# Reordering the run-out of a recurrent layer, its wide units and the first query loads in a four-layer kernel

### What does this kernel compute?

```python
x = _L0_xattn_ref(x, ctx_2048, mask_BxS2_bf1, ...)
x = _L1_xattn_ref(x, ctx_2048, 0, ...)
x = _L2_xattn_ref(x, ctx_2048, mask_Bx1xSxS2_ff0, ...)
x = _L3_xattn_ref(x, ctx_2048, ctx_2048, ...)
...
# layer 1, the recurrence and what follows it
s_new = a + w_l[..., None] * s
...
x = x + y * g @ Wo.T
xc = _ln(x, ln2_w, ln2_b)
...
rr = jax.nn.sigmoid(xr2 @ fWr.T)
kk = jnp.square(jax.nn.relu(xk2 @ fWk.T))
x = x + rr * (kk @ fWv.T)
...
# layer 2
scores = jnp.einsum('bkgld,bksd->bkgls', q, k) * scale
scores = scores + encoder_attention_mask[:, :, None, :, :]
attn = jax.nn.softmax(scores, axis=-1)
```

### What does the change do?

In layer 0 the first batch's query parts are written to DRAM ahead of the key spreads, and ScalarE issues the four query spreads. In the recurrent layer's batches 0 to 2 the late units rotate over four banks, each waiting for the copy three units back, and ScalarE copies the second late unit ahead of the square root. Behind the last batch the second batch's queries are projected after a transposition and copied after it is fetched, late units 5 to 8 lie one by one between slots -13 to -7, VectorE takes the first slots' maxima behind the channel mixing, GpSimd clears the value tiles earlier, and layer 2's units begin in slot -1 instead of -2.

```diff
             keep_keys0(sp, 0)
+            keep_queries0(sp, 0)
             sp.wait_ge(ones0_ready, 1)
             spread_keys0(sp, 0)
-            keep_queries0(sp, 0)
-            sp.wait_ge(zeros0_ready, len(q_rows0))
-            spread_queries0(sp, 0)
             spread0(sp, 1)
...
                 fetch_x(1, J0)
+                act.wait_ge(zeros0_ready, len(q_rows0))
+                spread_queries0(act, 0)
                 fetch_a(1, O1)
...
-        FIRST_UNIT = -2
-        IN_TAIL = -9
+        FIRST_UNIT = -1
+        IN_TAIL = -6
...
-            def late_bank(n):
+            def late_bank(b, n):
+                if b < B - 1:
+                    return (S0, S1, J0, J1)[n % 4]
                 return (S0, S1)[n % 2] if n < 4 else (J1, O1)[n % 2]
...
-                        if n >= 2:
+                        if b < B - 1 and n in (2, 3):
+                            pe.wait_ge(ahead_copied, u0 + 1 + IN_SCAN)
+                            pe.wait_ge(kv_ready, DIM1)
+                        elif b < B - 1 and n >= 4:
+                            pe.wait_ge(ahead_copied, u - 3)
+                        elif n >= 2:
                             pe.wait_ge(ahead_copied, u - 1)
...
                         second_batch()
                         flip_xc(2)
+                        second_queries(1)
                         pe.wait_ge(ahead_copied, LATE0 + 4)
                         slot(-13)
+                        ahead_late(5)
+                        project_fk(2)
                         slot(-12)
-                        project_fk(2)
                         project_fr(2)
-                        ahead_late(5)
                         slot(-11)
+                        slot(-10)
                         project_fv(2)
+                        slot(-9)
                         ahead_late(6)
-                        slot(-10)
-                        for n in range(7, LATE):
-                            ahead_late(n)
+                        slot(-8)
+                        ahead_late(7)
+                        slot(-7)
+                        ahead_late(8)
...
+                    if following != 2:
+                        late(1)
                     act.wait_ge(gvar_ready, 1)
                     act.activation(root, var, ACT.Sqrt).then_inc(groot_ready, 1)
-                    late(1)
                     if following == 2:
+                        late(1)
...
+                        pool.wait_ge(yg_ready, 1)
+                        clear_values2(pool)
                         root_of_tail(2)
-                        clear_values2(pool)
...
                         normalise_xc(b, 2)
-                        slot(-13)
                         mix_channels(2)
-                        slot(-12)
-                        slot(-11)
-                        slot(-10)
+                        for at in range(-LEAD2, IN_TAIL):
+                            slot(at)
```

More of the change, by code:

```diff
@@ L1523, in second_batch @@
                     keys_of(1)
-                    queries_of(1)
-                return slot, finish, second_batch
+                return slot, finish, second_batch, queries_of
             def pe_program(pe):
-                slot, finish, _ = pe_slots(pe)
+                slot, finish = pe_slots(pe)[0:2]
                 for at in range(IN_TAIL, LAST):
@@ L1597, in second_batch @@
                     keys2_act(act, J0, 1, 2)
-                    queries2_act(act, J0, 1, 2)
                 return slot, finish, second_batch
@@ L1910, in ahead_late @@
                         u = u0 + 1 + IN_SCAN + n
-                        if n >= 2:
+                        if b < B - 1 and n in (2, 3):
[4 more added lines that the diff above has]
+                        elif n >= 2:
                             pe.wait_ge(ahead_copied, u - 1)
-                        project_ahead(pe, late_bank(n), u)
+                        project_ahead(pe, late_bank(b, n), u)
                     project_ahead(pe, O1, u0)
@@ L2040, in main @@
                         pe.wait_ge(loaded["w2"], 16 * 5)
-                        slot, _, second_batch = slots2["pe"](pe)
+                        slot, _, second_batch, second_queries = slots2["pe"](pe)
                         keys2_pe(pe, J1, 0)
@@ L2109, in late @@
                     def late(n):
-                        copy_ahead(act, late_bank(n), u0 + 1 + IN_SCAN + n)
+                        copy_ahead(act, late_bank(b, n), u0 + 1 + IN_SCAN + n)
                     copy_ahead(act, O1, u0)
@@ L2197, in main @@
                         fetch_xc(b, 2)
+                        queries2_act(act, J0, 1, 2)
                         slot(-13)
+                        late(5)
                         slot(-12)
                         square_relu(2)
+                        slot(-11)
                         sigmoid_r(2)
-                        late(5)
-                        slot(-11)
+                        slot(-10)
                         fetch_fv(2)
+                        slot(-9)
                         late(6)
-                        slot(-10)
-                        for n in range(7, LATE):
-                            late(n)
+                        slot(-8)
+                        late(7)
+                        slot(-7)
+                        late(8)
                     else:
```

### What did one profiled run look like?

How to read it: one execution, slowest core, us unless ns; L and a number is a source line. 1 busy time by engine, 2 the same in 40 slices (tenths; PEclk the granted TensorE clock), 3 DMA queues, 4 the chain that set the end, 5 groups by cost and what they waited for, 6 DMA issues and landing times.

```text
span 1255.3 us, 17672 instructions
## 1 busy us (share of the span) xinstructions
PE 1188.2 (95%) x5928; PEld 836.3 (67%) x5936; DVE 793.9 (63%) x2357; ACT 536.3 (43%) x1233; POOL 215.9 (17%) x430
## 2 busy tenths in 40 slices
PE   5989899999897899999997999999999999999998
PEld 3566554656464444444435888888888888888787
DVE  4646376868585577778755666666656666666520
ACT  3355533435354255455553434343434344343332
POOL 3240152424245101020111000000000000000000
PEclk9999999999999799999999999999999999999999
DMA  7769032021116465254249230302112121400000
GB/s 230 178 167 269 18 117 84 34 76 41 69 43 195 140 198 155 85 166 141 77 151 311 101 127 8 113 23 99 37 60 75 46 90 31 171 1 2 1 9 26
DMA packets 95033, 124.42 MB, mean 99 GB/s; under 512 B 7264, under 2 KB 72960, under 8 KB 92704
## 3 DMA queue, kind: packets, MB, share of 16 engines
q1 hardware_dynamic: 94320, 123.00, 30.7%
q10 hardware_dynamic: 624, 0.30, 0.1%
HBM read 79.33 MB, written 43.65 MB: 98 GB/s over the span
## 4 chain that ended last, share of the span: by engine, by line
PE 84%; DVE 4%; ACT 3%; DMA 3%; issue 2%; POOL 2%; SPq 1%; ACTq 1%; POOLq 0%; DVEq 0%
PE J L2524 9%; PE J L2544 9%; PE TT L2532 9%; PE OO L1109 5%; PE OO L1112 5%; PE TT L2508 4%; PE S L2498 4%; PE OO L2498 4%; PE J L1112 3%; PE J L323 2%; PE J L1376 2%; PE OO L2765 2%; PE S L1348 2%; PE TT L323 2%; PE J L1109 2%
## 5 line engine op out<-in xcount | busy, mean ns | idle before, releaser
L2602 ACT ACTIVATE PT<-TT 128x512 f32<-128x512 f32 x128 | 76.4, 597 | 280.2 <-PE TT L2508 280.2
L2637 POOL COPY On<-probs 128x8 f32<-128x8 f32 x128 | 29.0, 227 | 470.2 <-DVE probs L2672 440.9
L2683 DVE TENSOR_SCALAR QK<-J,cols 128x256 f32<-128x256 f32 x126 | 61.0, 484 | 68.6 <-PE J L2524 68.6
L2672 DVE TENSOR_SCALAR probs<-probs,inv 128x257 f32<-128x257 f32 x256 | 79.0, 351 | 4.5
L2508 PE MATMUL TT<-ident,probs 128*128 128x128 f32 x512 | 76.9, 273 | 2.6 <-DVE probs L2672 2.6
L1112 PE MATMUL OO<-ctxT,weights_a 128*128 128x512 f32 x144 | 70.2, 610 | 5.8 <-SPq L307 3.4
L2508 PEld LDWEIGHTS TT<-ident,probs 128*128 128x128 f32 x512 | 63.8, 141 | 16.4 <-DVE probs L2672 3.8
L2678 DVE COPY km<-TT 128x256 f32<-128x256 f32 x128 | 54.2, 423 | 30.8 <-PE TT L2532 30.5
L2386 DVE TENSOR_TENSOR_SCAN early<-km,early 128x256 f32<-128x256 f32 x64 | 64.3, 1044 | 10.9 <-ACT early L2151 10.1
L1109 PE MATMUL OO<-weights_a,ctxT 128*128 128x512 f32 x136 | 67.8, 621 | 3.4 <-SPq L307 2.9
L2544 PE MATMUL J<-early,km 128*128 128x256 f32 x256 | 65.8, 379 | 0.3 <-DVE km L2678 0.3
(11 more groups left out here) (423 smaller groups left out, 2623.6 us busy)
## 6 DMA issues: line engine op xcount, KB each, us to landing
wide_keys<-weights_a SPq DMA_DIRECT2D x43, 256.0 KB, 2.1
wide_values<-weights_a SPq DMA_DIRECT2D x40, 256.0 KB, 2.0
weights_a<-wide_keys SPq DMA_DIRECT2D x16, 512.0 KB, 7.1
weights_a<-wide_values SPq DMA_DIRECT2D x16, 512.0 KB, 8.6
early<-wide_keys SPq DMA_DIRECT2D x16, 512.0 KB, 8.3
early<-wide_values SPq DMA_DIRECT2D x16, 512.0 KB, 8.8
query_parts<-weights_a SPq DMA_DIRECT2D x32, 192.0 KB, 2.9
weights_a<-in_L_xattn_wv SPq DMA_DIRECT2D x2, 2048.0 KB, 9.6
```

Of the source, the lines that this page charges most:

```text
L2602: act.activation(PT[:, n % 2, :], T0[:, :], ACT.Copy).then_inc(pt3_ready, 1)
L2672: ins = dve.tensor_scalar(P_[n % 2][:, qt, :], P_[n % 2][:, qt, :], inv[:, qt, n % 32:n % 32 + 1], None, ALU.mult)
```

### What were the times without the change?

| what | before |
|---|---|
| median of 3 runs | 1255.22 us (1253.77 to 1258.47) |
| the profiled execution | 1257.14 us |
| its span | 1255.3 us |
| TensorE busy | 1188.2 us, 95% |
| VectorE busy | 793.9 us, 63% |
| ScalarE busy | 536.3 us, 43% |
| granted TensorE clock, 404 to 424 us | 0.83 |
| the same, 424 to 434 us | 0.75 |
| the same, 434 to 441 us | 0.62 |
| TensorE busy in 424 to 434 us | 6.87 of 10 us |
| first score fill of layer 0 begins | 32.11 us |

### What was expected?

The prediction took the run-out to be bound by TensorE's waits, half clock and VectorE's maxima, and the batch ends by a ScalarE copy. Savings 7 + 2.5 + 0.5 = 10 us gave 1245.5, stated as 1246, range 1241 to 1252.

### Did it help?

Run time stayed within half a per cent, down by 0.49%.

| | before | after |
|---|---|---|
| median | 1257.34 us (1253.77 to 1261.02, 9 runs) | 1250.69 us (1247.41 to 1255.18, 9 runs) |
| ratio | | 0.9951, 95% interval 0.9931 to 0.9970 |
| the profiled execution | 1257.14 us | 1248.04 us |
| its span | 1255.3 us | 1246.2 us |

Side by side the change saves 0.49% (0.30 to 0.69), some 6 us, where 9 to 10 were forecast.

A forecast was written before the change was run, and what follows sets the result against it.

The forecast's parts named there:

- 7 from the run-out: Behind the last batch: 9 us gained by earlier scores, 1.8 given back inside the attention, 7 us saved.
- 2.5 from the batch ends: At three batch ends: four banks and the copy ahead of the root end the last copy earlier, 2.5 us in all.
- 0.5 from the start: At the start: queries land earlier, but VectorE's second-batch split until 32.38 and ScalarE's blocked issuing limit it; 0.5 us allowed.
- Several steps of the forecast up to the first unit: Run-out: mixing about 1.7 us earlier, full clock saves some 2 more, 2 MB load issued near 420, landing near 428.
- The step that VectorE would run through the 13 slots in 1.4 us each: Run-out: units 5 to 8 and three projections lie between score fills, so VectorE runs through 13 slots of 1.4 us.
- about 427: Run-out: counting 13 slots of 1.4 us from 406.3, the last slot before the scores is reached at about 427.
- scores begin about 432: End of the run-out: after the last slot's unit and its 2 MB load, scores begin about 432 instead of 440.92.
- 1.8 us for one unit more inside the attention: Layer 2's attention, taken as TensorE-bound: one more unit lies inside it and gives back 1.8 of the 9 us.
- ScalarE's last copy ends 0.9 us earlier at each of three ends: Batch ends: the last copy ends some 0.9 us earlier, where VectorE's chain takes over; 2.5 us in all.
- The step that the queries land about 4 us earlier: At the start, the queries land about 4 us earlier; only 0.5 us of gain was allowed.
- ScalarE was blocked on issuing: At the start: ScalarE, blocked on issuing, delays the second batch's split; in the slower case, chance 0.04, this costs 3 us.

### Why was the prediction right in direction and in range, and too large in size?

The measured saving is 6 us: 4 from the batch ends and about 2, by the traces, from the run-out (the work behind the recurrent layer's last batch, up to layer 2's first transposed scores). Three terms were forecast, in all 10 us: 7 from the run-out, 2.5 from the batch ends, 0.5 from the start. That the time still fell into the range 1241 to 1252 us, at 1250.69, is partly luck: the run-out missed its term by 5 us, and the batch ends gave 1.5 more than theirs. (10 us off the 1255.22 us measured before are 1245.2, not the 1245.5 of the sum; nothing hangs on it.)

**The main cause.** The reordered run-out would have paid what was forecast, but moving layer 2's first unit (a 128x512 tile of work done ahead for layer 3) from slot -2 to -1 also moved its store, which had held back 1.4 MB of spread reads in SyncE's program. These reads now run ahead of the 24 KB of score maxima, which take 10.5 us in place of 3.1, and TensorE stands 5.37 us before its first scores. With the reads held behind the maxima by one wait, and nothing else different, TensorE's wait is gone and the kernel takes 0.9913 of the time before (0.9893 to 0.9933) in place of 0.9951; the run-out and the attention behind it together shrink by 7.61 us in place of 2.05. With the first unit put back into slot -2, all else as changed, the wait was gone too (0.9918, 0.9893 to 0.9943). With the run-out's part alone in the kernel before, the wait was there (4.41 us) and the kernel took 0.9981 (0.9964 to 0.9999).

**The run-out.** Several steps of the forecast up to the first unit held: the mixing started earlier, the projection at 3.78 us took 1.89, and the 2 MB load landed in time, 7.7 us after its issue. The step that VectorE would run through the 13 slots in 1.4 us each did not hold. Where a unit or a projection (1.7 us) lies between two slots' fills (0.44 us), VectorE waits for TensorE, six times and 4.4 us in all (after, timeline, the longest of the six):

```profile
402.07 0.42 DVE L1668 CUSTOM_DVE_ANT_0 mask_b<-S,early 128x256 f32<-128x256 f32 x1 [1.00 <-PE S L1348]
```

The unit of the last slot still began at 422.31, which in the old trace's time (5.4 us later, as its run-out opened at 392.80 instead of 387.40) is 427.7, against "about 427". That agreement is luck: 13 slots of 1.4 us from 406.3 end at 424.5, not at 427, and the slots themselves began at 405.0 in that time and took longer. The step that cost the forecast its size is the next, that scores follow the unit at once ("scores begin about 432"): they began at 430.84, 436.2 in the old time. The forecast asked when the load of the weights would land, and not when the maxima would, though these are the other transfer that the first scores wait for, nor what else would start earlier once the unit had moved.

**What was given back.** The forecast gave back 1.8 us for one unit more inside the attention. With the reads held, so without the DMA wait, it measured 0.79 (layer 2 234.82 us against 234.03), because the added unit of slot 62 partly fills gaps: two waits there of 0.20 and 1.55 us before became one of 0.74. The other 1.84 of the 2.63 us that layer 2 lengthened are the slow clock behind the wait: the first three slots of scores take 10.84 us there (430.84 to 441.68), and 9.01 both before and with the reads held. From 431 to 441 us the granted clock was 0.79 of full speed after the change (table of windows), where the first ten microseconds of scores had 1.00 both before and with the reads held:

```profile
431.00:441.00 10.00, 10.00 (x37) 5.23 (x36) 7.64 (x29) 4.31 (x5) 0.00 (x0) 0.79 0.14 54
```

The columns are the stretch, its length, the busy time of TensorE, its weight loads, VectorE, ScalarE and GpSimd, then granted clock, DMA share and GB/s. The clock had gone to half, 1.2 of 2.4 GHz, by the unit before the wait (3.16 us where one at full clock takes 1.88), after a stretch in which TensorE only did score fills at VectorE's pace. The Trainium skill, "TensorE: Matmul & The Clock Gate", Part 1, says that the default state is throttled and activity releases it. The trace agrees: the first unit behind the wait still takes 3.18 us, the next 1.96.

**The batch ends.** The forecast was that ScalarE's last copy ends 0.9 us earlier at each of three ends, where VectorE's chain takes over. The mechanism was right, its size too small: with the four banks and the earlier copy alone in the kernel before, each end gained 1.3 to 1.4 us, 4.0 in all. Before, ScalarE's last copy ended at 329.70 and VectorE's chain at 328.42, so the copy had 1.3 us to move before VectorE took over, and it is not the end either. The chain of waits of the kernel before (critical view) goes on through the last store's issue and SyncE's part of the meeting:

```profile
329.01 0.69 ACT weights_a L1125
329.71 0.02 issue
329.72 0.36 SPq L1146
...
330.22 0.23 SPq L306
...
331.16 0.70 DVE QT L2316
```

With that part alone the copy moved by 1.4 us within its batch, and the store's issue and the meeting as far. VectorE's own end came 0.2 us behind the copy's, and the issue of 0.36 us hides it. In the changed kernel the third meeting was 0.4 us shorter still; why is not known.

**The start.** Half a microsecond was allowed. The step that the queries land about 4 us earlier failed: they landed 0.9 us earlier. The write of their parts was issued at 17.18 instead of 23.12, and ScalarE's spreads went out at 23.01 instead of 26.61, but then they took until 31.2 while SyncE issued the key spreads of the batch's two halves (21.87 to 27.2) and then more query spreads; whether those held them up was not tried. The second batch's split ended at 34.44 instead of 32.38, but hardly because ScalarE was blocked on issuing, as forecast. The tile that ScalarE copies next came late from TensorE (timeline, before and after):

```profile
19.48 3.65 PE L1109 MATMUL J<-early,ctxT 128*128 128x512 f32 x4 [2.81 <-DMA early<-in_L_xattn_wv]
22.96 0.60 PE L315 MATMUL OO<-ident,xn 128*128 128x128 f32 x4
```

```profile
20.81 3.75 PE L1109 MATMUL J<-early,ctxT 128*128 128x512 f32 x4 [4.59 <-DMA early<-in_L_xattn_wv]
24.36 1.06 PE L315 MATMUL OO<-ident,xn 128*128 128x128 f32 x4
25.00 0.60 ACTq L571 DMA_DIRECT2D km<-query_parts  x1
25.65 1.02 ACT L810 ACTIVATE V<-OO,cols 128x256 f32<-128x256 f32 x2 [8.79 <-PE OO L315]
```

TensorE ended it at 25.42, 1.9 us later than before, since a 512 KB load of wide weights landed 10.5 us after its issue in place of 9.0 and the matmuls behind it ran at a slower clock; ScalarE's issuing, over at 25.60, added 0.2. Whether the query parts' write, now issued while that load was in flight, delayed it was not tried. What the start is worth in all cannot be seen: the recurrent layer began at 151.69 and 152.58 us in two kernels without this part, 153.66 in the kernel before, and at 152.27, 152.64 and 154.77 in three with it. No run changed this part alone.

**The rest.** Layer 3, which the change does not touch, took 575.41 us in three of the six kernels' traces, 577.10 in two and 578.47 in one, with no relation to what was changed. The 1.7 us that it gives to the 9.1 between the two profiled spans are therefore not put down to the change.

### What carries over to other kernels?

A wait on one queue often holds back more than its own transfer: everything issued behind it in program order. Before moving the work that a store or load waits for, list what stands behind it in that queue's program, and ask what these will run beside if they go as soon as their own conditions allow. If the next stage waits for a small transfer, try holding the large reads that are not yet urgent behind its landing, by a wait; here that took 5.56 us off the two stages. And count a gain at a barrier to the last thing in the chain, the issue of the last store included.

### What did the runs show of the hardware?

A 24 KB DMA issued by ScalarE took at most 3.1 us beside the tail of a 2 MB load, and 10.5 us when 1.4 MB of spread reads had also been issued 4 us earlier by SyncE. That another engine issued it gave it no way past them. The DMA engines were busy 0.93 and 0.91 of the time in the stretches from 415 and from 420 us (table of windows, as above), against 0.75 and 0.70 in the same stretches with the reads held:

```profile
415.00:420.00 5.00, 3.27 (x16) 1.24 (x16) 4.99 (x31) 0.12 (x2) 1.57 (x7) 0.80 0.93 303
420.00:425.00 5.00, 4.66 (x12) 1.61 (x10) 3.25 (x18) 0.34 (x1) 0.00 (x0) 0.51 0.91 306
```

The Trainium skill, "DMA: Bandwidth & Descriptors", Issuing engines are not separate DMA queues, says that transfers started by the scalar, sync or gpsimd engine run on the same 16 DMA engines and interleave. The 10.5 against 3.1 us agree. How the engines divide their time between the two was not measured.

The slow clock also falls at different places in otherwise equal stretches: the first 15 us of the run-out had a granted clock of 1.00, 0.89 and 0.77 in the changed kernel, the one with the reads held and the one with the unit in slot -2, whose programs are the same there. From the opening transposition to the first score fill these took 10.36, 11.99 and 13.73 us. So the place of the slow clock alone moves a run-out by up to some 3 us, more than the run-out part of this change saved.
